# Attention kernel: the new keys' probabilities of four units turned in one transpose, and four units' outputs gathered in one PSUM bank

## The chip, the cores and the metric

The kernel runs on the 8 cores of one Trainium2 chip, each with its own four of the 32 sequences and no talk between them. The time is that of one execution on the device, in microseconds, of the slowest core. The engines named here are TensorE (PE, with its weight loads as PEld), VectorE (DVE), ScalarE (ACT), GpSimd (POOL) and SyncE (SP), which issues most DMAs.

## What is computed

A residual stream x (32 sequences of 32 tokens, width 512) goes through three small adapted linear layers and then one attention layer with a paged cache. The attention is what the change touches:

```python
q = rope(rmsnorm(x @ Wq.T)); k = rope(rmsnorm(x @ Wk.T)); v = x @ Wv.T    # 32 query heads, 8 key heads, D = 128
k_all = concat([k_cache[pages], k], axis=1)                               # 512 cached keys, then 32 new ones
v_all = concat([v_cache[pages], v], axis=1)
scores = einsum("bqhd,bkhd->bhqk", q, k_all) * D ** -0.5                  # keys and values repeated for 4 query heads each
scores = where(valid, scores, -1e30)                                      # cached keys from cache_seqlens on are masked
o = einsum("bhqk,bkhd->bqhd", softmax(scores), v_all)
x = x + o.reshape(b, s, 4096) @ Wo.T
```

All of it is in fp32 or, for scores and the output projection, as three float32r products of high and low halves.

## The kernel before, in words

A core's four sequences and eight key heads make 32 units (UNITS); a unit s is one sequence and one key head, s = 8 b + k. Its queries are 32 tokens x 4 heads = 128 columns, its keys 512 cached and 32 new, 544 (KEYS). All engines have an order written out by hand, with semaphores between them; every engine works through its own list in order.

PE runs, for s from 3 to 31: scores(s), turn_p(s-2), values(s-3), turn_k(s+2) (lines 1012 to 1022). All matmuls stand at the helper's line 823 in the profile.
- scores(s): 6 float32r matmuls of queries and keys into the one pair of score banks, 0 and 1. It waits for the new keys to be placed, for k_lo of its unit, and for the reduction of the unit before (max_done), which frees the banks.
- turn_p(s) (line 966): 5 transposes of 128 columns of the probabilities pr: four of cached keys into bank PT_A, one with the 32 new keys and 96 columns of zeros into PT_B. It waits for normalise(s).
- values(s): 5 fp32 matmuls (two records each in the profile) of v_buf and the turned probabilities pt into the first 128 columns of O_BANK. The fifth uses the new values with zeros in the other partitions.
- turn_k(s) (line 938): 4 transposes of the cached keys, which arrive token by token.
- at s = 8 also add_residual: 4 fp32 matmuls (8 records) that put x into SUM_BANK, in which the output projection is then accumulated. After the loop add_output(c), 32 steps of three 512-column matmuls, begins between the last units.

ScalarE, for each s: split_k_high(s+1) (line 486, the high half of the turned keys), copy_pt(s-2) (line 504, 640 columns out of PSUM), o_high(s-3) (line 510, the high half of the unit's output, 128 columns), exponentials(s) (line 495). VectorE, for each s from 7 on: split_k_low(s+1) (line 757), reduce(s) (line 721: mask added, minimum taken), normalise(s-1) (lines 731 and 733: reciprocal of the sum, product with 544 columns), o_low(s-3) (line 739). In units 4 to 6 reduce(s) stands before split_k_low(s+1). In units 5 and 6 some last work on the queries stands in the loop too. POOL places the new keys and splits weights, and gathers the cache rows by indirect DMA; SP loads weights, waiting for proj_done and later for pv_done before it reuses a buffer, and moves new values from v_tok into v_buf (line 293).

Of the kernel before, what the change touches and what calls it, by code (L numbers as in the profile page):

```python
# [31 lines left out]
KCH = -(-KEYS // P)  # L32
KPAD = KCH * P
# [44 lines left out]
def build(nc, a, out):  # L78
    with ExitStack() as ctx:
# [27 lines left out]


# [8 lines left out]
        def place(name, shape, dt=F32):  # L117
# [11 lines left out]
        pr = place("pr", [2, KPAD])  # L129
        pt = place("pt", [2, KPAD])  # L130
# [10 lines left out]
        keys[0], v_buf[0] = place("k_buf0", [VCH, HK * HD]), place("v_buf0", [KCH, HK * HD])  # L141
        second = at[0]
        keys[1], v_buf[1] = place("k_buf1", [VCH, HK * HD]), place("v_buf1", [KCH, HK * HD])
# [27 lines left out]
        PROJ = [m % 4 for m in range(NPRO - 4)] + [O_BANK, SUM_BANK, O_BANK, 3]  # L171
        TURN = [(PT_A, PT_B)[n % 2] for n in range(KB + QB - 2)] + [SUM_BANK] * 2
# [30 lines left out]
        v_padded, pr_padded, mask_done, kn_lo_done, kn_placed, kt_done = (  # L203
            sem("v_padded"), sem("pr_padded"), sem("mask_done"), sem("kn_lo_done"), sem("kn_placed"), sem("kt_done"))
# [68 lines left out]
        @block.sync  # L273
        def _(sp):
            sp.dma_start(ids[:], a["ids"]).then_inc(ids_in, 16)
            sp.dma_start(x_t[:], a["x_t"]).then_inc(x_in, 16)
            sp.dma_start(w0b[:], a["l0_b"]).then_inc(w0b_in, 16)
            sp.dma_start(w0a[:], a["l0_a"]).then_inc(w0a_in, 16)

            sp.dma_start(w2b[0:R2], a["l2_b"]).then_inc(w2b_in, 16)  # L280
            sp.dma_start(w2a[:], a["l2_a"]).then_inc(w2a_in, 16)
            sp.dma_start(norm_w[:], a["norms"]).then_inc(norm_in, 16)

            sp.wait_ge(exp_in[0], 16 * B)
            sp.dma_start(w2[:], a["l2_w"]).then_inc(w2_in, 16)

            def load_new_values(b):
                sp.wait_ge(v_copied, VB)
                sp.wait_ge(v_padded, b % 2 + 1)
                if b >= 2:  # L290

                    sp.wait_ge(pv_done, HK * (b - 1))
                sp.dma_start(v_buf[b % 2][0:S, VCH], v_tok[S * b:S * (b + 1)]).then_inc(vn_in[b], 16)

            for m in range(NPRO + OB):
                if m == WRING:

                    sp.wait_ge(l1_done, 1)
                elif NPRO <= m < NPRO + WRING:

                    sp.wait_ge(pv_done, (HK // 2, HK - 1, SPLIT_FROM - 3, SPLIT_FROM - 1)[m - NPRO])
                old = m - (WRING if m >= NPRO else 2 * WRING)
                if 0 <= old < NPRO:

                    sp.wait_ge(proj_done, old + 1)
                elif old >= NPRO:

                    for c in range(KC * (old - NPRO + 1) - 2, KC * (old - NPRO + 1)):
                        w_low_ready(sp, c)
                sp.dma_start(block_home(m), a["l3_w"][m]).then_inc(block_ready(m)[0], 16)  # L310
                if m == NPRO - 1:
                    load_new_values(0)
                    load_new_values(1)
                if m == NPRO + 1:
                    load_new_values(2)
                    load_new_values(3)

            for h in range(2):
                cols = slice(DM // 2 * h, DM // 2 * (h + 1))
                sp.wait_ge(y_copied, h + 1)  # L320
                sp.dma_start(out[:, cols], out_sb[:, cols]).then_inc(out_stored, 16)
            sp.wait_ge(out_stored, 32)
# [3 lines left out]
        def _(pool):  # L326
# [9 lines left out]
            nc.gpsimd.memset(v_buf[0][:, VCH], 0.0).then_inc(v_padded, 1)  # L336
# [5 lines left out]
            def gather_values(b):  # L342
                gather(v_buf[b % 2][:, 0:VCH].rearrange("p c n -> p (c n)"), a["v_rows"], kv_idx[:, b:b + 1], v_in[b])
# [22 lines left out]
            nc.gpsimd.memset(v_buf[1][:, VCH], 0.0).then_inc(v_padded, 1)  # L366
# [54 lines left out]
        def _(act):  # L421
# [66 lines left out]
            def exponentials(s):  # L488
                act.wait_ge(max_done, s + 1)
                if s >= 2:  # L490

                    act.wait_ge(p_turned, s - 1)
                else:
                    act.wait_ge(pr_padded, 1)
# [4 lines left out]
            def copy_pt(s):  # L499

                act.wait_ge(p_turned, s + 1)
                if s >= 2:
                    act.wait_ge(pv_done, s - 1)
                nc.scalar.copy(pt[:, s % 2],  # L504
                               ps[:, PT_A:PT_B + 1].rearrange("p b n -> p (b n)")[:, 0:KPAD]).then_inc(pt_copied, 1)

            def o_high(s):

                act.wait_ge(pv_done, s + 1)
                nc.scalar.copy(unit(qo_hi, s), ps[:, O_BANK, 0:P]).then_inc(o_hi_done, 1)  # L510
# [38 lines left out]
            for s in range(3, UNITS + 3):  # L549
# [8 lines left out]
                o_high(s - 3)  # L558
# [6 lines left out]
            for h in range(2):  # L565
                cols = slice(DM // 2 * h, DM // 2 * (h + 1))
                nc.scalar.copy(out_sb[:, cols], ps[:, SUM_BANK, cols]).then_inc(y_copied, 1)  # L567

        @block.vector
        def _(dve):  # L570
# [156 lines left out]
            def normalise(s):  # L727
# [5 lines left out]
                nc.vector.tensor_scalar(pr[:, p, 0:KEYS], pr[:, p, 0:KEYS], row_inv[:, p:p + 1], None,  # L733
                                        ALU.mult).then_inc(p_normed, 1)

            def o_low(s):

                dve.wait_ge(o_hi_done, s + 1)
                nc.vector.tensor_tensor(unit(qo_lo, s), ps[:, O_BANK, 0:P], unit(qo_hi, s).bitcast(F32),
                                        ALU.subtract).then_inc(o_lo_done, 1)  # L740
# [21 lines left out]
            nc.vector.memset(pr[:, :, KEYS:KPAD], 0.0).then_inc(pr_padded, 1)  # L762
# [33 lines left out]
            for s in range(3, UNITS + 3):  # L796
# [14 lines left out]
                o_low(s - 3)  # L811
# [9 lines left out]
        def _(pe):  # L821
# [134 lines left out]
            def turn_p(s):  # L956
# [7 lines left out]
                for c in range(KCH):  # L964
                    o = ps[:, PT_A, tile(c)] if c < VCH else ps[:, PT_B, 0:P]
                    ins = nc.tensor.transpose(o, pr[:, s % 2, tile(c)], ident)  # L966
                ins.then_inc(p_turned, 1)

            def values(s):
                b, k = s // HK, s % HK  # L970
                if k == 0:
                    pe.wait_ge(v_in[b], 16)
                    pe.wait_ge(vn_in[b], 16)
                pe.wait_ge(pt_copied, s + 1)
                if s == 0:

                    pe.wait_ge(roped, KB + 7)
                else:

                    pe.wait_ge(o_lo_done, s)  # L980
                for c in range(KCH):
                    ins = mm(ps[:, O_BANK, 0:P], v_buf[b % 2][:, c, tile(k)], pt[:, s % 2, tile(c)],
                             c == 0, c == KCH - 1)
                ins.then_inc(pv_done, 1)

# [4 lines left out]
            def add_output(c):  # L990

                q, h = c // KC, c % KC
                if h == 0:
                    pe.wait_ge(o_lo_done, HK * (B - 1) + q + 1)
                w_low_ready(pe, c)
                for n, (o, w) in enumerate(((qo_hi, w_hi), (qo_hi, w_lo), (qo_lo, w_hi))):
                    ins = mm(ps[:, SUM_BANK], o[:, q, :, h], w[:, q % 2, chunk(h)], False, c == HQ - 1 and n == 2)
# [14 lines left out]
            for s in range(3, UNITS):  # L1012
# [89 lines left out]
```

## Time and profile before

| | us |
|---|---|
| median of 3 runs | 204.05 (204.0 to 204.07) |
| the profiled execution | 204.38 |
| its span on the slowest core, core 7 | 202.6 |
| the spans of all cores | 199.3 to 202.6 |
| PE, PEld busy | 181.7 (90%), 149.9 (74%) |
| DVE, ACT, POOL busy | 125.6 (62%), 115.3 (57%), 59.6 (29%) |
| granted PE clock | 1.0 on every core |

The first 75 us are the three small layers and the projections, the next 100 us the loop over units, the last 24 us the rest of the output projection. Matmul records overlap: the difference between two starts is what one costs in a row of many, and a record's own length is longer.

### The profile page before, as it was taken

To read this page: it belongs to the slowest core of one execution; us is meant where nothing else is said; L and a number is where in the kernel's file an instruction comes from. 1 tells how busy PE (TensorE), PEld (TensorE's weight loads), DVE (VectorE), ACT (ScalarE), POOL (GpSimd) and SP (SyncE) were. 2 spreads that over 40 slices of the span, in tenths; PEclk is the share of its full clock that TensorE was granted. 3 is DMA by queue.
4 is the path that set the end of the run, shared out by engine and by line. 5 is a ranking of instruction groups with operands and counts; after the bars stand their busy time and mean duration, and the time that the engine had idled before them with its cause. 6 is when DMAs were issued, how large, how long until landed. Compare 5 with 4: busy or idle time off the path is not lost.

```text
span 202.6 us, 3468 instructions; the slowest of 8 cores (199.3 to 202.6 us)
## 1 busy us (share of the span) xinstructions
PE 181.7 (90%) x1156; PEld 149.9 (74%) x1156; DVE 125.6 (62%) x342; ACT 115.3 (57%) x307; POOL 59.6 (29%) x119
## 2 busy tenths in 40 slices
PE   4430989999997999999999999999999999999993
PEld 3420248444442556699999999999999999999993
DVE  1061024191499689999886787877877786247770
ACT  2006010352456477788876777777778776548761
POOL 4760010001122244470401524440366440002220
PEclk9999999999999999999999999999999999999999
DMA  3999899999999947978698895517324934006501
GB/s 75 298 314 309 255 281 311 335 340 346 303 315 327 349 117 256 265 309 294 218 291 281 264 336 188 236 26 265 152 97 136 353 70 183 3 0 205 209 0 52
DMA packets 6768, 45.41 MB, mean 224 GB/s; under 512 B 960, under 2 KB 1472, under 8 KB 2912
## 3 DMA queue, kind: packets, MB, share of 16 engines
q1 hardware_dynamic: 4416, 24.13, 36.6%
q0 software_dynamic: 2192, 20.97, 30.7%
q8 instruction: 9, 0.15, 0.3%
q10 hardware_dynamic: 144, 0.10, 0.2%
q14 instruction: 7, 0.06, 0.1%
HBM read 44.41 MB, written 0.26 MB: 221 GB/s over the span
## 4 chain that ended last, share of the span: by engine, by line
PE 72%; DMA 21%; issue 2%; POOL 1%; DVE 1%; ACT 1%; ACTq 0%; DVEq 0%
PE ps L823 56%; DMA w_in<-in_l_w 14%; PE ps L966 8%; PE ps L938 7%; DMA w_exp<-in_l_w,e_idx 7%; POOL w_exp L328 1%; PE ps L919 1%; DMA ids<-in_ids 1%; DVE sm L721 1%; ACT pr L495 0%; ACT k_hi L486 0%; PE ps L857 0%; DVE x_t L618 0%; ACT l_tok L439 0%; ACT r_out L567 0%
## 5 line engine op out<-in xcount | busy, mean ns | idle before, releaser
L823 PE MATMUL ps<-pt,v_buf 128*128 128x128 f32 x320 | 41.0, 275 | 0.0
L823 PEld LDWEIGHTS ps<-pt,v_buf 128*128 128x128 f32 x320 | 38.2, 192 | 0.2 <-issue 0.2
L757 DVE TENSOR_TENSOR k_lo<-ps,k_hi 128x512 fp32r<-128x512 f32 x32 | 22.1, 690 | 16.5 <-ACT k_hi L486 16.5
L823 PE MATMUL ps<-w_in,x_t 128*128 128x512 f32 x64 | 29.1, 594 | 1.4 <-DMA w_in<-in_l_w 1.4
L504 ACT COPY pt<-ps 128x640 f32<-128x640 f32 x32 | 22.2, 692 | 9.5 <-PE ps L966 9.5
L263 POOL TENSOR_TENSOR w_lo<-w_in,w_hi 128x512 fp32r<-128x512 f32 x11 | 14.5, 1320 | 38.7 <-ACT w_hi L521 27.8
L495 ACT ACTIVATE pr<-sm,sm_min 128x544 f32<-128x544 f32 x32 | 24.1, 753 | 0.1
L453 ACT ACTIVATE sq_out<-ps 128x128 f32<-128x128 f32 x40 | 11.1, 278 | 22.8 <-PE ps L823 21.8
L721 DVE CUSTOM_DVE_ANT_0 sm<-ps,mask 128x544 f32<-128x544 f32 x32 | 22.9, 716 | 1.0 <-issue 0.5
L966 PE MATMUL ps<-consts_sb,pr 128*128 128x128 f32 x160 | 22.7, 272 | 0.0
L823 PE MATMUL ps<-k_hi,qo_hi 128*128 128x288 f32 x64 | 21.7, 339 | 0.8 <-DVE sm_min L721 0.7
L823 PEld LDWEIGHTS ps<-w_in,x_t 128*128 128x128 f32 x64 | 11.5, 190 | 13.3 <-issue 11.0
L938 PE MATMUL ps<-consts_sb,k_buf 128*128 128x128 f32 x128 | 19.1, 273 | 0.0
L486 ACT CAST k_hi<-ps 128x512 fp32r<-128x512 f32 x32 | 18.4, 574 | 0.9 <-PE ps L938 0.7
L823 PE MATMUL ps<-k_lo,qo_hi 128*128 128x288 f32 x64 | 18.5, 289 | 0.0
L966 PEld LDWEIGHTS ps<-consts_sb,pr 128*128 128x128 f32 x160 | 18.3, 140 | 0.2
L823 PE MATMUL ps<-k_hi,qo_lo 128*128 128x288 f32 x64 | 18.4, 287 | 0.0
L510 ACT CAST qo_hi<-ps 128x128 fp32r<-128x128 f32 x32 | 8.5, 266 | 14.6 <-PE ps L823 14.6
L733 DVE TENSOR_SCALAR pr<-pr,row_inv 128x544 f32<-128x544 f32 x32 | 16.1, 503 | 1.1
L938 PEld LDWEIGHTS ps<-consts_sb,k_buf 128*128 128x128 f32 x128 | 15.0, 141 | 1.2 <-DVE k_lo L757 0.6
L263 DVE TENSOR_TENSOR w_lo<-w_in,w_hi 128x512 fp32r<-128x512 f32 x21 | 13.3, 693 | 3.6 <-ACT w_hi L521 3.6
L521 ACT CAST w_hi<-w_in 128x512 fp32r<-128x512 f32 x24 | 13.1, 618 | 3.8 <-PE ps L823 3.8
(102 smaller groups left out, 319.6 us busy)
## 6 DMA issues: line engine op xcount, KB each, us to landing
w_in<-in_l_w SPq DMA_DIRECT2D x16, 1024.0 KB, 11.3
w_more<-in_l_w SPq DMA_DIRECT2D x4, 1024.0 KB, 22.6
w<-in_l_w SPq DMA_DIRECT2D x1, 1024.0 KB, 8.4
v_buf<-v_tok SPq DMA_DIRECT2D x4, 128.0 KB, 15.3
w2a<-in_l_a SPq DMA_DIRECT2D x1, 320.0 KB, 6.7
x_t<-in_x_t SPq DMA_DIRECT2D x1, 256.0 KB, 2.8
w0b<-in_l_b SPq DMA_DIRECT2D x1, 256.0 KB, 5.4
w0a<-in_l_a SPq DMA_DIRECT2D x1, 256.0 KB, 5.8
```

The costliest lines, as they stand in the source:

```text
L263: ops.tensor_tensor(w_lo[:, q % 2, chunk(part)], w_in[:, (NPRO + q) % WRING, chunk(part)], w_hi[:, q % 2, chunk(part)].bitcast(F32), ALU.s ...
L453: nc.scalar.activation(sq_out[:], ps[:, PROJ[m], tile(h)], ACT.Square, accum_out=stat[:, n % 2, SQ, h:h + 1]).then_inc(sq_done, 1)
L486: nc.scalar.copy(k_hi[:, s % 2, 0:L], ps[:, KT_BANK[s]]).then_inc(k_hi_done, 1)
L495: nc.scalar.activation(pr[:, s % 2, 0:KEYS], sm[:, s % 2], ACT.Exp, bias=sm_min[:, s % 2:s % 2 + 1], scale=-1.0, accum_out=row_sum[:, s % ...
L504: nc.scalar.copy(pt[:, s % 2], ps[:, PT_A:PT_B + 1].rearrange("p b n -> p (b n)")[:, 0:KPAD]).then_inc(pt_copied, 1)
L521: nc.scalar.copy(w_hi[:, q % 2, chunk(part)], w_in[:, m % WRING, chunk(part)]).then_inc(w_hi_done, 1)
L721: nc.vector.tensor_tensor_reduce(out=sm[:, p], in0=ps[:, 0:2].rearrange("p b n -> p (b n)")[:, SC:SC + KEYS], in1=mask[:, b % 2], scale=-S ...
L733: nc.vector.tensor_scalar(pr[:, p, 0:KEYS], pr[:, p, 0:KEYS], row_inv[:, p:p + 1], None, ALU.mult).then_inc(p_normed, 1)
L757: nc.vector.tensor_tensor(k_lo[:, s % 2, 0:L], ps[:, KT_BANK[s]], k_hi[:, s % 2, 0:L].bitcast(F32), ALU.subtract).then_inc(k_lo_done, 1)
L823: return nc.tensor.matmul(o, lhsT, rhs, start=start, stop=stop)
L938: ins = nc.tensor.transpose(ps[:, KT_BANK[s], tile(c)], k_buf[b][:, c, tile(k)], ident)
L966: ins = nc.tensor.transpose(o, pr[:, s % 2, tile(c)], ident)
```

## The change

For the new keys, four units (GROUP = 128 / 32) are put side by side. normalise(s) writes the 512 probabilities of cached keys back to pr and the 32 of new keys into pr_new, at 32 columns for each unit of the group. When the fourth unit is there, one transpose turns pr_new into PT_B, and copy_new(g) brings it to pt_new with the new keys of unit u at partitions 32 u to 32 u + 31. turn_p is left with 4 transposes and copy_pt with 512 columns.

The outputs of a group share one PSUM bank, 128 columns each, and groups alternate between O_BANK and SUM_BANK. values(s) has 4 products of cached values; after those of the fourth unit follow 4 products for the new keys of the whole group, one for each unit, with v_new, which holds a unit's new values at its own 32 partitions and zeros at the others. o_high and o_low are done once a group, on 512 columns, behind group_done. v_new is filled by 4 DMAs a sequence instead of one; those of the first two sequences also wait for 11 projections. The output projection and the residual go to bank 2, and add_residual moves from unit 8 to behind the loop.

The diff, cut to its core (empty lines, and places that only follow a renamed bank or a dropped memset, are left out):

```diff
--- before.py
+++ after.py
@@ -29,8 +29,7 @@
 KEYS = L + S
-KCH = -(-KEYS // P)
-KPAD = KCH * P
+GROUP = P // S
@@ -105,6 +104,8 @@
+        v_new = sb("v_new", [2, HK // GROUP, GROUP, HD])
@@ -126,8 +127,8 @@
         mask = place("mask", [2, KEYS])
-        pr = place("pr", [2, KPAD])
-        pt = place("pt", [2, KPAD])
+        pr, pr_new = place("pr", [2, KEYS]), place("pr_new", [2, P])
+        pt, pt_new = place("pt", [2, L]), place("pt_new", [2, P])
@@ -138,9 +139,9 @@
         first = at[0]
-        keys[0], v_buf[0] = place("k_buf0", [VCH, HK * HD]), place("v_buf0", [KCH, HK * HD])
+        keys[0], v_buf[0] = place("k_buf0", [VCH, HK * HD]), place("v_buf0", [VCH, HK * HD])
         second = at[0]
-        keys[1], v_buf[1] = place("k_buf1", [VCH, HK * HD]), place("v_buf1", [KCH, HK * HD])
+        keys[1], v_buf[1] = place("k_buf1", [VCH, HK * HD]), place("v_buf1", [VCH, HK * HD])
@@ -169,6 +170,8 @@
         PROJ = [m % 4 for m in range(NPRO - 4)] + [O_BANK, SUM_BANK, O_BANK, 3]
+        GROUP_BANK = [(O_BANK, SUM_BANK)[g % 2] for g in range(UNITS // GROUP)]
+        Y_BANK = 2
@@ -200,8 +203,9 @@
         qk_turned, qk_stored, v_copied = sem("qk_turned"), sem("qk_stored"), sem("v_copied")
-        v_padded, pr_padded, mask_done, kn_lo_done, kn_placed, kt_done = (
-            sem("v_padded"), sem("pr_padded"), sem("mask_done"), sem("kn_lo_done"), sem("kn_placed"), sem("kt_done"))
+        v_padded, mask_done, kn_lo_done, kn_placed, kt_done = (
+            sem("v_padded"), sem("mask_done"), sem("kn_lo_done"), sem("kn_placed"), sem("kt_done"))
+        new_turned, new_copied, group_done = sem("new_turned"), sem("new_copied"), sem("group_done")
@@ -240,6 +244,11 @@
+        def group(ap, g):
+            h = g % (HK // GROUP)
+            return ap[:, GROUP * h:GROUP * (h + 1), seq(GROUP * g // HK)].rearrange("p k t h -> p k (t h)")
@@ -285,12 +294,12 @@
             def load_new_values(b):
-                sp.wait_ge(v_copied, VB)
-                sp.wait_ge(v_padded, b % 2 + 1)
...
-                    sp.wait_ge(pv_done, HK * (b - 1))
-                sp.dma_start(v_buf[b % 2][0:S, VCH], v_tok[S * b:S * (b + 1)]).then_inc(vn_in[b], 16)
+                    sp.wait_ge(group_done, HK // GROUP * (b - 1))
+                for u in range(GROUP):
+                    sp.dma_start(v_new[seq(u), b % 2, :, u],
+                                 v_tok[seq(b)].rearrange("p (g u d) -> p g u d", u=GROUP, d=HD)[:, :, u]).then_inc(vn_in[b], 16)
@@ -309,6 +318,9 @@
                 if m == NPRO - 1:
+                    sp.wait_ge(v_padded, 1)
+                    sp.wait_ge(v_copied, VB)
+                    sp.wait_ge(proj_done, NPRO - 1)
@@ -333,14 +345,14 @@
                     gather(w_exp[:, b, kcs].rearrange("p k n -> p (k n)"), a[table], e_idx[:, b:b + 1], exp_in[h])
-            nc.gpsimd.memset(v_buf[0][:, VCH], 0.0).then_inc(v_padded, 1)
+            nc.gpsimd.memset(v_new[:].rearrange("p b g u d -> p (b g u d)"), 0.0).then_inc(v_padded, 1)
...
             def gather_values(b):
-                gather(v_buf[b % 2][:, 0:VCH].rearrange("p c n -> p (c n)"), a["v_rows"], kv_idx[:, b:b + 1], v_in[b])
+                gather(v_buf[b % 2][:].rearrange("p c n -> p (c n)"), a["v_rows"], kv_idx[:, b:b + 1], v_in[b])
@@ -501,13 +510,19 @@
                     act.wait_ge(pv_done, s - 1)
-                nc.scalar.copy(pt[:, s % 2],
-                               ps[:, PT_A:PT_B + 1].rearrange("p b n -> p (b n)")[:, 0:KPAD]).then_inc(pt_copied, 1)
-            def o_high(s):
-                act.wait_ge(pv_done, s + 1)
-                nc.scalar.copy(unit(qo_hi, s), ps[:, O_BANK, 0:P]).then_inc(o_hi_done, 1)
+                nc.scalar.copy(pt[:, s % 2], ps[:, PT_A]).then_inc(pt_copied, 1)
+            def copy_new(g):
+                act.wait_ge(new_turned, g + 1)
+                if g >= 2:
+                    act.wait_ge(group_done, g - 1)
+                nc.scalar.copy(pt_new[:, g % 2], ps[:, PT_B, 0:P]).then_inc(new_copied, 1)
+            def o_high(g):
+                act.wait_ge(group_done, g + 1)
+                nc.scalar.copy(group(qo_hi, g), ps[:, GROUP_BANK[g]].rearrange("p (k n) -> p k n", k=GROUP)).then_inc(o_hi_done, 1)
@@ -555,7 +570,10 @@
                     copy_pt(s - 2)
-                o_high(s - 3)
+                    if (s - 2) % GROUP == GROUP - 1:
+                        copy_new((s - 2) // GROUP)
+                if (s - 3) % GROUP == GROUP - 1:
+                    o_high((s - 3) // GROUP)
@@ -730,14 +748,19 @@
                 dve.wait_ge(sums_inverted, s + 1)
-                nc.vector.tensor_scalar(pr[:, p, 0:KEYS], pr[:, p, 0:KEYS], row_inv[:, p:p + 1], None,
+                g, u = s // GROUP, s % GROUP
+                if g >= 2 and u == 0:
+                    dve.wait_ge(new_turned, g - 1)
+                nc.vector.tensor_scalar(pr_new[:, g % 2, seq(u)], pr[:, p, L:KEYS], row_inv[:, p:p + 1], None, ALU.mult)
+                nc.vector.tensor_scalar(pr[:, p, 0:L], pr[:, p, 0:L], row_inv[:, p:p + 1], None,
...
-            def o_low(s):
-                dve.wait_ge(o_hi_done, s + 1)
-                nc.vector.tensor_tensor(unit(qo_lo, s), ps[:, O_BANK, 0:P], unit(qo_hi, s).bitcast(F32),
-                                        ALU.subtract).then_inc(o_lo_done, 1)
+            def o_low(g):
+                dve.wait_ge(o_hi_done, g + 1)
+                nc.vector.tensor_tensor(group(qo_lo, g), ps[:, GROUP_BANK[g]].rearrange("p (k n) -> p k n", k=GROUP),
+                                        group(qo_hi, g).bitcast(F32), ALU.subtract).then_inc(o_lo_done, 1)
@@ -808,7 +830,8 @@
                     normalise(s - 1)
-                o_low(s - 3)
+                if (s - 3) % GROUP == GROUP - 1:
+                    o_low((s - 3) // GROUP)
@@ -900,9 +923,8 @@
-                pe.wait_ge(q_lo_done, QB)
                 for oc in range(KC):
-                    mm(ps[:, SUM_BANK, tile(oc)], x3_t[:, oc], ident, oc == 0, False)
+                    mm(ps[:, Y_BANK, tile(oc)], x3_t[:, oc], ident, oc == 0, False)
@@ -961,27 +983,45 @@
                     pe.wait_ge(pt_copied, s)
-                for c in range(KCH):
-                    o = ps[:, PT_A, tile(c)] if c < VCH else ps[:, PT_B, 0:P]
-                    ins = nc.tensor.transpose(o, pr[:, s % 2, tile(c)], ident)
+                for c in range(VCH):
+                    ins = nc.tensor.transpose(ps[:, PT_A, tile(c)], pr[:, s % 2, tile(c)], ident)
                 ins.then_inc(p_turned, 1)
+                g, u = s // GROUP, s % GROUP
+                if u == GROUP - 1:
+                    if g:
+                        pe.wait_ge(new_copied, g)
+                    nc.tensor.transpose(ps[:, PT_B, 0:P], pr_new[:, g % 2], ident).then_inc(new_turned, 1)
...
                     pe.wait_ge(v_in[b], 16)
-                    pe.wait_ge(vn_in[b], 16)
                 pe.wait_ge(pt_copied, s + 1)
-                if s == 0:
-                    pe.wait_ge(roped, KB + 7)
-                else:
-                    pe.wait_ge(o_lo_done, s)
-                for c in range(KCH):
-                    ins = mm(ps[:, O_BANK, 0:P], v_buf[b % 2][:, c, tile(k)], pt[:, s % 2, tile(c)],
-                             c == 0, c == KCH - 1)
+                g, u = s // GROUP, s % GROUP
+                o = ps[:, GROUP_BANK[g]]
+                if u == 0:
+                    if g == 0:
+                        pe.wait_ge(roped, KB + 7)
+                    elif g == 1:
+                        pe.wait_ge(q_lo_done, QB)
+                    else:
+                        pe.wait_ge(o_lo_done, g - 1)
+                for c in range(VCH):
+                    ins = mm(o[:, tile(u)], v_buf[b % 2][:, c, tile(k)], pt[:, s % 2, tile(c)],
+                             u == 0 and c == 0, False)
                 ins.then_inc(pv_done, 1)
+                if u == GROUP - 1:
+                    pe.wait_ge(vn_in[b], 16 * GROUP)
+                    pe.wait_ge(new_copied, g + 1)
+                    for j in range(GROUP):
+                        ins = mm(o[:, tile(j)], v_new[:, b % 2, g % (HK // GROUP), j], pt_new[:, g % 2],
+                                 False, j == GROUP - 1)
+                    ins.then_inc(group_done, 1)
@@ -991,10 +1031,10 @@
                 if h == 0:
-                    pe.wait_ge(o_lo_done, HK * (B - 1) + q + 1)
+                    pe.wait_ge(o_lo_done, (HK * (B - 1) + q) // GROUP + 1)
...
                 for n, (o, w) in enumerate(((qo_hi, w_hi), (qo_hi, w_lo), (qo_lo, w_hi))):
-                    ins = mm(ps[:, SUM_BANK], o[:, q, :, h], w[:, q % 2, chunk(h)], False, c == HQ - 1 and n == 2)
+                    ins = mm(ps[:, Y_BANK], o[:, q, :, h], w[:, q % 2, chunk(h)], False, c == HQ - 1 and n == 2)
@@ -1020,9 +1060,8 @@
                     turn_k(s + 2)
-                if s == HK:
-                    add_residual()
+            add_residual()
...
             values(UNITS - 3)
```

## Rows read from the trace of the kernel before

**Rows 1.** The page's chain that ended last, by engine.
```profile
PE 72%; DMA 21%; issue 2%; POOL 1%; DVE 1%; ACT 1%; ACTq 0%; DVEq 0%
```

**Rows 2.** Windows: stretch, length, busy (records) of PE, PEld, DVE, ACT, POOL, clock.
```profile
96.49:109.27 12.78, 12.78 (x116) 12.78 (x114) 10.28 (x29) 9.25 (x22) 2.90 (x11) 1.00 0.82 284
...
109.27:166.33 57.06, 57.06 (x503) 57.06 (x502) 42.50 (x121) 43.48 (x101) 24.93 (x59) 1.00 0.55 192
...
169.17:178.69 9.52, 9.52 (x70) 9.13 (x71) 3.52 (x11) 4.49 (x11) 0.00 (x0) 1.00 0.06 23
...
20.00:40.00 20.00, 18.50 (x106) 10.25 (x107) 3.89 (x17) 2.60 (x12) 0.95 (x1) 1.00 0.96 292
```

**Rows 3.** Timeline of one unit: start, us, engine, line, operation, idle before.
```profile
123.54 0.38 PE L823 MATMUL ps<-k_hi,qo_hi 128*128 128x288 f32 x1
123.54 0.75 ACT L495 ACTIVATE pr<-sm,sm_min 128x544 f32<-128x544 f32 x1
...
124.29 0.57 ACT L486 CAST k_hi<-ps 128x512 fp32r<-128x512 f32 x1
...
124.37 0.71 PE L966 MATMUL ps<-consts_sb,pr 128*128 128x128 f32 x5
...
124.89 0.69 DVE L757 TENSOR_TENSOR k_lo<-ps,k_hi 128x512 fp32r<-128x512 f32 x1 [0.71 <-ACT k_hi L486]
124.91 1.28 PE L823 MATMUL ps<-pt,v_buf 128*128 128x128 f32 x10
125.11 0.70 ACT L504 COPY pt<-ps 128x640 f32<-128x640 f32 x1 [0.25 <-PE ps L966]
125.50 0.71 DVE L721 CUSTOM_DVE_ANT_0 sm<-ps,mask 128x544 f32<-128x544 f32 x1
...
126.03 0.60 PE L938 MATMUL ps<-consts_sb,k_buf 128*128 128x128 f32 x4
126.14 0.08 DVE L721 DVE_READ_ACCUMULATOR2_ANT sm_min<- 128x1 f32 x1
...
126.23 0.27 ACT L510 CAST qo_hi<-ps 128x128 fp32r<-128x128 f32 x1 [0.42 <-PE ps L823]
126.34 0.50 DVE L733 TENSOR_SCALAR pr<-pr,row_inv 128x544 f32<-128x544 f32 x1
...
126.39 0.38 PE L823 MATMUL ps<-k_hi,qo_hi 128*128 128x288 f32 x1
126.39 0.75 ACT L495 ACTIVATE pr<-sm,sm_min 128x544 f32<-128x544 f32 x1
```

**Rows 4.** Timeline at the last unit, where no keys are turned.
```profile
168.94 0.08 DVE L721 DVE_READ_ACCUMULATOR2_ANT sm_min<- 128x1 f32 x1
...
169.17 0.37 PE L823 MATMUL ps<-k_hi,qo_hi 128*128 128x288 f32 x1 [0.17 <-DVE sm_min L721]
```

**Rows 5.** Groups by line, 109.27 to 166.33 us: busy, mean ns.
```profile
L504 ACT COPY pt<-ps 128x640 f32<-128x640 f32 x20 | 13.9, 693 | 5.1 <-PE ps L966 5.1
...
L510 ACT CAST qo_hi<-ps 128x128 fp32r<-128x128 f32 x21 | 5.6, 266 | 8.9 <-PE ps L823 8.9
...
L739 DVE TENSOR_TENSOR qo_lo<-ps,qo_hi 128x128 fp32r<-128x128 f32 x20 | 5.7, 284 | 0.5 <-ACT qo_hi L510 0.5
L731 DVE RECIPROCAL row_inv<-row_sum 128x1 f32<-128x1 f32 x20 | 3.2, 158 | 0.0
```

**Rows 6.** Tile v_tok, timelines of PE and SP: issues and landing.
```profile
L293 SPq DMA_DIRECT2D v_buf<-v_tok x4: 513/540/609, 48.8 to 134.8; - x4
...
DMA to landing us min/median/max: 2.3/15.3/27.5
...
77.54 0.70 PE L823 MATMUL ps<-k_hi,qo_hi 128*128 128x288 f32 x1
...
99.63 0.33 SPq L310 DMA_DIRECT2D w_in<-in_l_w  x1
```

More of the change, by code:

```diff
@@ L365, in _ @@
             pool.wait_ge(l1_done, 1)
-            nc.gpsimd.memset(v_buf[1][:, VCH], 0.0).then_inc(v_padded, 1)
             pool.wait_ge(idx_ready, 3)
@@ L492, in exponentials @@
                     act.wait_ge(p_turned, s - 1)
-                else:
-                    act.wait_ge(pr_padded, 1)
                 nc.scalar.activation(pr[:, s % 2, 0:KEYS], sm[:, s % 2], ACT.Exp,
@@ L566, in _ @@
                 cols = slice(DM // 2 * h, DM // 2 * (h + 1))
-                nc.scalar.copy(out_sb[:, cols], ps[:, SUM_BANK, cols]).then_inc(y_copied, 1)
+                nc.scalar.copy(out_sb[:, cols], ps[:, Y_BANK, cols]).then_inc(y_copied, 1)
         @block.vector
@@ L761, in _ @@
             nc.vector.memset(mask[:, :, L:KEYS], 0.0)
-            nc.vector.memset(pr[:, :, KEYS:KPAD], 0.0).then_inc(pr_padded, 1)
             scale_rotated(0)
@@ L972, in values @@
                     pe.wait_ge(v_in[b], 16)
-                    pe.wait_ge(vn_in[b], 16)
                 pe.wait_ge(pt_copied, s + 1)
-                if s == 0:
-                    pe.wait_ge(roped, KB + 7)
-                else:
-                    pe.wait_ge(o_lo_done, s)
-                for c in range(KCH):
-                    ins = mm(ps[:, O_BANK, 0:P], v_buf[b % 2][:, c, tile(k)], pt[:, s % 2, tile(c)],
-                             c == 0, c == KCH - 1)
-                ins.then_inc(pv_done, 1)
+                g, u = s // GROUP, s % GROUP
[10 more added lines that the diff above has]
+                             u == 0 and c == 0, False)
+                ins.then_inc(pv_done, 1)
+                if u == GROUP - 1:
[5 more added lines that the diff above has]
+                    ins.then_inc(group_done, 1)
             for m in range(NPRO - 2):
```

## Prediction

> **What bounds the kernel now.** I read the page's busy list and chain first, then the windows of the attention loop, then the timeline of one unit, then the place at the last unit where TensorE (PE) waits. The chain of waits is 72% PE [rows 1], and the loop over 32 units fills the stretch up to 178 us. From 109.27 to 166.33 us there are 20 identical iterations of 2.853 us (57.06 / 20), in which PE is busy all the time [rows 2]. So PE is the engine to beat there; the question is how much shorter a unit can become before another limit takes over.
>
> One iteration s issues on PE: scores(s), the turn of the probabilities of unit s-2, values(s-3), the turn of the keys of unit s+2. By the starts in the timeline [rows 3] these take 0.83, 0.54 (5 transposes), 1.12 (10 matmul records, two for each of 5 fp32 products) and 0.36 us: 2.85. A transposition thus costs 0.54 / 5 = 0.108 us and a matmul record 0.112.
>
> Beside it runs **a ring over ScalarE and VectorE**, set by the order of the instructions on ScalarE: split_k_high(s+1), copy_pt(s-2), o_high(s-3), exponentials(s). exp(s-1) starts at 123.54; k_hi(s+1) stands behind it (124.29, +0.75); k_lo(s+1) on VectorE needs it (124.89, +0.60); reduce(s) is queued behind k_lo (125.50, +0.61) and its minimum is out at 126.14 + 0.08 = 126.22 (+0.72) [rows 3]; exp(s) could start 0.04 later, which is what a hand-over between engines takes in the same rows (k_hi's end, 124.86, to k_lo; the values' end, 126.19, to o_high, 126.23). That is R = 0.75 + 0.60 + 0.61 + 0.72 + 0.04 = 2.72 us a unit, against 2.853 for PE. Now it starts at 126.39, held by o_high, which started at 126.23 when the values of its unit were done [rows 3]. scores(s+1) must also wait for that minimum, since the scores have one pair of banks: where the turn of a key is missing (units 30 to 31) PE does stop for it, starting at 169.17, 0.15 after the minimum's 169.02 [rows 4]. The ring is 0.13 us a unit behind PE as the limit, hidden.
>
> **The change part by part.** I call the iteration in which the fourth unit of a group has its values (s = 6, 10, ... 30) heavy and the three others light.
>
> *PE, light.* One transposition and two records fewer: 2.85 - 0.11 - 0.22 = 2.52 us; the light one that also turns the new keys of the group takes 2.63.
>
> *PE, heavy.* Four transposes, 8 records of the cache and 4 products of new keys, 8 records: 2.85 - 0.11 + 6 x 0.112 = 3.41 us. A group is 2 x 2.52 + 2.63 + 3.41 = 11.08, against 4 x 2.853 = 11.41: PE alone would gain 0.33 us a group, all of it the three transposes; the products are as many as before (40 records).
>
> *Where the light gain goes.* 2.52 and 2.63 are under R, and the change takes nothing out of the ring: exp still has 544 columns, k_hi, k_lo and reduce are as they were. copy_pt shrinks, but it lies between k_hi's end and the minimum: from 125.11 with at most 0.69 us, done by 125.8, while the minimum comes at 126.22 [rows 3]; the copy of the turned new keys (128 columns, 0.27 by the nearest row [rows 5]) fits behind it. So a light unit takes 2.72, not 2.52.
>
> *Heavy unit.* exp(s) stands behind o_high(g) on ScalarE, and o_high(g) now waits for all 16 records: scores 0.83, transposes 0.43, then 1.28 for the first ten records to be out (124.91 to 126.19) plus 6 x 0.112, and 0.04 to o_high's start: 3.25 us after the scores began. It copies 512 columns in 0.57 (as k_hi [rows 3]), and exp starts at its end less the 0.10 by which back-to-back ScalarE instructions overlap (o_high 126.23 + 0.27 against exp 126.39): X = 3.72 us. PE itself goes on at 3.41 to scores(s+1), but exp(s+1), (s+2), (s+3) follow exp(s) by R each, and scores(s+4) starts with the minimum that releases exp(s+3), 0.11 after that exp: a group takes X + 3R + 0.11 = 3.72 + 8.16 + 0.11 = 11.99 us. That is 0.58 more than 11.41. In every group PE stands idle some 0.9 us.
>
> The copy's own cost falls: four of 0.266 become one of 0.57 [rows 3, 5], 0.49 us a group less of ScalarE. The Trainium skill (VectorE: DVE Perf Modes, "The TRN2 errata") says that ScalarE and VectorE pay a fixed cost per instruction, so that one large tile is cheaper than many small ones; by its table the four 128-column copies take 1.00 us and the one of 512 takes 0.57. The trace agrees. I take nothing for the 0.49, because ScalarE waits in each unit and what counts is where the one long copy stands: ahead of an exp that used to wait for 0.27 us of copy and now waits for 0.57 and for six more records.
>
> *VectorE.* normalise gets one more instruction on 32 columns, not in the trace. Bounds: below by 0.158 (reciprocal, 1 column), above by 0.284 (128 columns) [rows 5]; I take 0.16. It delays the normalised probabilities from 0.62 after the minimum (126.34 + 0.50) to at most 0.90; the transposes start 0.15 + 0.83 = 0.98 after it, so it is hidden, with 0.1 to 0.2 to spare. Where that cover fails in a heavy unit, it adds to X: up to 0.1 a group. o_low(g), 512 columns, 0.69 as k_lo [rows 3], starts at 3.85 and ends at 4.54, before k_lo of the next unit can start (3.72 + 1.35 = 5.07): hidden.
>
> *Other parts.* The new values go in by 4 queue entries a sequence, issued when 11 projections are done (about 78 us, 0.54 us an issue, so the first sequence's by 80); SP's next issue is at 99.6, so nothing is held up behind the new wait there. They are needed at about 98.6. Landing took 2.3 to 27.5 us [rows 6]: I take 0, with 9 us as the upper end. One memset on POOL of 2048 columns for two of 1024, and the lost memset of pr on VectorE, lie in the first 45 us, where transfers of weights, 21% of the span, make the chain [rows 1]: 0. The masks, softmax sums and all loads of the output weights keep their places.
>
> **Sum**, against the profiled execution (204.38 us; its slowest core spans 202.6):
> - Iterations 4 and 5, up to 96.49 us, now two of 2.85 = 5.70: PE would need 2.52 + 2.63 = 5.15. Here reduce is ahead of k_lo on VectorE, so the ring is not closed in that order. I take -0.4, bounds -0.55 and 0.
> - Units 6 to 10 (96.49 to 109.27, 12.78 us [rows 2]): heavy with a turn of queries, 4 x 0.108 = 0.44 us, in it: 11.99 + 0.44 = 12.43, and the residual's 8 records no longer stand in the loop: -0.35.
> - Five groups from 10 to 30: 5 x 0.58 = +2.9.
> - scores(30) to scores(31): no turn of a key; PE is free at 3.07 instead of 2.84: +0.23.
> - scores(31) to the end of the last values (9.52 us [rows 2]), packed: the residual comes in (8 records, +0.90), 2 transposes (-0.22) and 6 records of units 28 to 30 (-0.67) go, unit 31 has 16 records instead of 10 (+0.67): +0.68. From there to the end nothing changes.
>
> -0.4 - 0.35 + 2.9 + 0.23 + 0.68 = +3.06: 207.4 in a profiled execution. That one lies 0.33 above the median of the runs, so I forecast **207.1 us**. Bounds: R by 0.05 either way over 18 light units (0.9), the long copy up to 0.67 instead of 0.57 (+0.6; the copies of 640 columns take 0.693 [rows 5]), the head and tail 0.4: 205.7 to 208.9.
>
> **Rivals.**
> *PE remains the limit (faster).* If the ring can run at 2.52 us, for instance because k_hi gets ahead of the end of exp, each unit follows PE: 24 transposes of 0.108, -2.6, 201.4 us. For it: PE is busy for 57.06 of 57.06 us, its weight loads too [rows 2]. The Trainium skill (Perfetto Trace Analysis, "Identifying Performance Opportunities") says to work on the most-contended engine, judged for TensorE by the busy share of its weight loads; by that rule this change is well aimed. Against: the ring's links are rows of a dependency each, with 0.03 us or less between them, and PE already stops for it where it has 0.36 less to do. It decides from R = 2.72 - 3.0 / 18 = 2.55 down: there the change breaks even. Chance 0.17.
> *Break even.* R between 2.54 and 2.58. Chance 0.07.
> *Slower still.* The new values land late: if they take the longest landing, 27.5 us from 80 us, values of group 0 wait about 9 us: 216. Or the small instruction and the long copy are both at their upper bounds, 0.2 a group, +1.2: 208.2, in the forecast's range. Chance of the former 0.03.
> *A slower PE clock through the idle time.* The granted clock was 1.00 from 20 to 40 us where PE was busy 18.5 of 20 and its weight loads 10.25 [rows 2]; the new gaps are smaller. I give it no chance of its own.
>
> **How the numbers follow.** Forecast 0.73, its own range 205.7 to 208.9. The range is 204.2 to 209.2: it leaves out most of the faster case (0.16) and the late values (0.03). A measurement of this kernel can tell 0.2%, 0.4 us. Slower: 0.73 + 0.03 = 0.76; same 0.07; faster 0.17.
>
> **What the profile will show.** Right: PE waits for sm_min in three of four units, 0.6, 0.2 and 0.1 us; starts of scores 3.4, 3.1, 2.7, 2.7 us apart, 11.99 a group; exp behind a 0.57 us copy that starts 3.25 after the scores; k_hi still idle-free behind exp. Wrong: light units at 2.52 (the ring is shorter), a heavy one with exp before the copy's end, PE waiting for pr (normalise too late), or PE waiting on v_new at about 98 us.

## The result and the profile after

The changed kernel takes 206.33 us (median of 4 runs, 205.95 to 206.81) against 204.03: ratio 1.013, interval 1.010 to 1.016. Measured again on another chip, beside some of the experiments below, it took 206.07 against 202.87: 1.015, interval 1.0124 to 1.0176. It is slower, by 2.3 and 3.2 us. A chip also has a slower state, with a lower granted clock on the cores of one die or both, so the times compared here are medians of fast executions alone; of exp_first, copy_next and bank_only there was only one each, and their whole times decide nothing.

The profiled execution took 205.95 us; its slowest core, again core 7, spans 204.1. First the page's busy time:

```profile
PE 182.1 (89%) x1132; PEld 147.7 (72%) x1132; DVE 129.2 (63%) x349; ACT 110.8 (54%) x291; POOL 58.8 (29%) x118
```

The 24 matmul records fewer are the transposes saved, and ScalarE is 4.5 us less busy (115.3 before); VectorE is 3.6 us busier (125.6 before), chiefly by normalise's second instruction. PE and ScalarE have less to do, and the time grew. The windows say where. Their columns are those of [rows 2]; the stretches run from scores(6) to scores(10), from there to scores(30), to scores(31), to the end of the last values, and to the end:

```profile
94.91:107.36 12.45, 12.05 (x105) 11.58 (x103) 10.34 (x30) 8.31 (x20) 2.69 (x11) 1.00 0.97 291
107.36:167.28 59.92, 57.94 (x488) 55.81 (x486) 44.61 (x127) 40.80 (x91) 24.65 (x59) 1.00 0.65 190
167.28:170.23 2.95, 2.95 (x28) 2.95 (x27) 2.28 (x8) 1.78 (x4) 0.00 (x0) 1.00 0.75 197
170.23:180.26 10.03, 10.03 (x80) 9.84 (x78) 3.19 (x10) 3.98 (x9) 0.00 (x0) 1.00 0.13 50
180.26:204.10 23.84, 20.81 (x90) 20.49 (x88) 14.03 (x22) 14.35 (x27) 4.30 (x3) 0.98 0.35 99
```

The 20 iterations from scores(10) on take 59.92 us instead of 57.06 [rows 2], 11.98 a group instead of 11.41, and PE's busy time leaves 1.98 us of them, 0.40 a group. By the starts of its work PE loses more, 11.98 - 11.08 = 0.90 us a group: a matmul's record is longer than what it costs in a row of many, and covers part of the gap behind it. The timeline of one group of units shows how (its columns are those of [rows 3]). Only the rows that answer to [rows 3] stand here, from the heavy unit's scores on:

```profile
119.34 0.37 PE L846 MATMUL ps<-k_hi,qo_hi 128*128 128x288 f32 x1
...
120.60 1.06 PE L846 MATMUL ps<-pt,v_buf 128*128 128x128 f32 x8
...
121.50 1.06 PE L846 MATMUL ps<-pt_new,v_new 128*128 128x128 f32 x8
121.82 0.08 DVE L739 DVE_READ_ACCUMULATOR2_ANT sm_min<- 128x1 f32 x1
...
122.59 0.59 ACT L525 CAST qo_hi<-ps 128x512 fp32r<-128x512 f32 x1 [1.20 <-PE ps L846]
...
122.74 0.38 PE L846 MATMUL ps<-k_hi,qo_hi 128*128 128x288 f32 x1
...
123.07 0.75 ACT L504 ACTIVATE pr<-sm,sm_min 128x544 f32<-128x544 f32 x1
...
123.81 0.57 ACT L497 CAST k_hi<-ps 128x512 fp32r<-128x512 f32 x1
...
124.42 0.69 DVE L780 TENSOR_TENSOR k_lo<-ps,k_hi 128x512 fp32r<-128x512 f32 x1 [0.52 <-ACT k_hi L497]
...
125.03 0.71 DVE L739 CUSTOM_DVE_ANT_0 sm<-ps,mask 128x544 f32<-128x544 f32 x1
125.67 0.08 DVE L739 DVE_READ_ACCUMULATOR2_ANT sm_min<- 128x1 f32 x1
...
125.79 0.75 ACT L504 ACTIVATE pr<-sm,sm_min 128x544 f32<-128x544 f32 x1 [0.91 <-DVE sm_min L739]
...
125.90 0.37 PE L846 MATMUL ps<-k_hi,qo_hi 128*128 128x288 f32 x1 [0.39 <-DVE sm_min L739]
...
128.50 0.75 ACT L504 ACTIVATE pr<-sm,sm_min 128x544 f32<-128x544 f32 x1 [0.55 <-DVE sm_min L739]
...
128.61 0.38 PE L846 MATMUL ps<-k_hi,qo_hi 128*128 128x288 f32 x1
...
131.21 0.75 ACT L504 ACTIVATE pr<-sm,sm_min 128x544 f32<-128x544 f32 x1 [0.38 <-DVE sm_min L739]
...
131.32 0.37 PE L846 MATMUL ps<-k_hi,qo_hi 128*128 128x288 f32 x1
```

The minimum of the heavy unit is out at 121.90, yet its exp starts at 123.07: behind the long copy, which itself waited 1.20 us for the 16 records. From that exp on, k_hi, k_lo, reduce and the next exp follow each other without a gap in each round (the first, whole: 123.07, 123.81, 124.42, 125.03, 125.79), 2.72, 2.71 and 2.71 us a round, and each of the next three scores starts 0.11 us after an exp. Scores are 3.40, 3.16, 2.71 and 2.71 us apart.

### The profile page after: what moved, and what is told of

Its sections match the earlier page's. It is cut to its first block, busy times and chain, and to the rows that moved or that the text cites. A ratio compares the mean times of both kernels' runs of the same rounds, so it can differ in the third digit from the quotient of the medians.

```text
span 204.1 us, 3409 instructions; the slowest of 8 cores (203.3 to 204.1 us)
## 1 busy us (share of the span) xinstructions
PE 182.1 (89%) x1132; PEld 147.7 (72%) x1132; DVE 129.2 (63%) x349; ACT 110.8 (54%) x291; POOL 58.8 (29%) x118
## 4 chain that ended last, share of the span: by engine, by line
PE 45%; ACT 4%; issue 4%; DVE 4%; ACTq 0%
PE ps L846 36%; PE ps L987 5%; PE ps L960 3%; ACT pr L504 2%; DVE sm L739 2%; ACT k_hi L497 2%; DVE k_lo L780 1%; PE ps L994 0%; DVE r_out L717 0%; PE ps L941 0%; ACT r_out L585 0%; ACTq L78 0%; DVE pr_new L755 0%; DVE pr L756 0%; DVE sm_min L739 0%
## 5 line engine op out<-in xcount | busy, mean ns | idle before, releaser
L846 PE MATMUL ps<-pt,v_buf 128*128 128x128 f32 x256 | 33.8, 275 | 0.0
L846 PEld LDWEIGHTS ps<-pt,v_buf 128*128 128x128 f32 x256 | 31.2, 192 | 0.0
L513 ACT COPY pt<-ps 128x512 f32<-128x512 f32 x32 | 18.8, 587 | 8.6 <-PE ps L987 8.6
L987 PE MATMUL ps<-consts_sb,pr 128*128 128x128 f32 x128 | 19.3, 273 | 0.0
L846 PEld LDWEIGHTS ps<-k_hi,qo_hi 128*128 128x128 f32 x64 | 12.0, 188 | 7.2 <-issue 5.3
L756 DVE TENSOR_SCALAR pr<-pr,row_inv 128x512 f32<-128x512 f32 x32 | 15.9, 495 | 0.0
L373 POOL CAST k_hi<-kn_hi 128x32 fp32r<-128x32 f32 x32 | 7.1, 223 | 27.3 <-PE ps L846 19.6
```

The costliest lines, as they stand in the source:

```text
L513: nc.scalar.copy(pt[:, s % 2], ps[:, PT_A]).then_inc(pt_copied, 1)
L756: nc.vector.tensor_scalar(pr[:, p, 0:L], pr[:, p, 0:L], row_inv[:, p:p + 1], None, ALU.mult).then_inc(p_normed, 1)
L846: return nc.tensor.matmul(o, lhsT, rhs, start=start, stop=stop)
L987: ins = nc.tensor.transpose(ps[:, PT_A, tile(c)], pr[:, s % 2, tile(c)], ident)
```

## The experiments

My theory: PE's gain is lost to the order of ScalarE's instructions. k_hi stands behind exp, which closes a ring of 2.72 us that a lighter PE unit cannot follow, and exp stands behind the long, late copy, which starts the ring 1 us late once a group. The rivals: PE is still the limit; or the cost lies in the work itself, a shared bank, late products or a 512-column copy, whatever its place.

Each time is compared with the kernel before on the same chip. exp_first, copy_next, k_first_after and bank_only ran on a chip on which the kernel before took 209.25 us. In the trace of exp_first there, PE's granted clock was 0.86 of full speed, between the levels of 1.2 and 2.4 GHz on average, while the projections' weights came in, and 1.00 in the loop (same columns, core 0):

```profile
45.00:70.00 25.00, 24.90 (x66) 11.66 (x65) 14.08 (x35) 11.42 (x47) 4.08 (x8) 0.86 0.96 336
...
100.00:180.00 80.00, 80.00 (x673) 78.23 (x671) 58.48 (x168) 54.70 (x119) 26.59 (x70) 1.00 0.60 193
```

So the distances of the scores in the loop can be compared between chips, whole times cannot.

**exp_first: exp ahead of the long copy.**

```diff
+                if s < UNITS:
+                    exponentials(s)
                 if (s - 3) % GROUP == GROUP - 1:
                     o_high((s - 3) // GROUP)
-                if s < UNITS:
-                    exponentials(s)
```

> The changed kernel with one swap on ScalarE: exponentials(s) ahead of o_high(g). Theory (the order of ScalarE's queue opens the gap: exp stands behind the long copy, and the ring exp, k_hi, k_lo, reduce is longer than PE's light unit): exp of the heavy unit starts 2.6 us after its scores instead of 3.7, the copy then delays only k_hi, and a group takes 11.35 us instead of 11.98: six groups, -3.5 to -3.8 us, about 202.6. Rival (the cost lies in the work itself: products that come late, a 512-column copy, a shared bank): the swap gives nothing or under 0.1 us a group, 206.

Measured: 207.67 us in one execution, against 209.25; the changed kernel is 1.3 to 1.5% slower than the kernel before on the other two chips. So the loss seems to be gone, and what shows it is the distances. The timeline of PE and the instructions around the long copy (core 0):

```profile
121.84 0.37 PE L846 MATMUL ps<-k_hi,qo_hi 128*128 128x288 f32 x1
...
124.44 0.75 ACT L504 ACTIVATE pr<-sm,sm_min 128x544 f32<-128x544 f32 x1 [0.55 <-DVE sm_min L739]
...
125.19 0.56 ACT L525 CAST qo_hi<-ps 128x512 fp32r<-128x512 f32 x1
...
125.25 0.38 PE L846 MATMUL ps<-k_hi,qo_hi 128*128 128x288 f32 x1
...
125.66 0.59 ACT L497 CAST k_hi<-ps 128x512 fp32r<-128x512 f32 x1
...
125.79 0.69 DVE L762 TENSOR_TENSOR qo_lo<-ps,qo_hi 128x512 fp32r<-128x512 f32 x1 [0.63 <-ACT qo_hi L525]
...
126.40 0.68 DVE L780 TENSOR_TENSOR k_lo<-ps,k_hi 128x512 fp32r<-128x512 f32 x1
...
127.86 0.37 PE L846 MATMUL ps<-k_hi,qo_hi 128*128 128x288 f32 x1
```

exp starts 2.60 us after its scores, as expected. Scores are 3.41, 2.61, 2.71, 2.72 us apart, a group takes 11.45 us; I expected 11.35. The tenth that is missing is on VectorE: k_hi ends at 126.25, but k_lo starts at 126.40, behind the long subtraction o_low. That the same copy and the same products cost 0.53 us a group less in another place speaks against the work itself.

**copy_next: the long copy and its subtraction one iteration later.**

```diff
                 if s + 1 < UNITS:
                     split_k_high(s + 1)
+                if s > 4 and (s - 4) % GROUP == GROUP - 1:
+                    o_high((s - 4) // GROUP)
...
-                if (s - 3) % GROUP == GROUP - 1:
-                    o_high((s - 3) // GROUP)
```

(and o_low likewise on VectorE, behind normalise)

> The changed kernel with o_high(g) and o_low(g) moved into the next iteration: the long copy behind k_hi(s+2) and ahead of copy_pt, its subtraction behind normalise. Theory: the copy is out of the ring altogether; a heavy unit is held only by the turn of its key (k_hi at 3.63), a group takes 11.15 us, -0.83 against 11.98, PE waits under 0.1 us a unit: about 201.3, faster than both kernels. Rival (ring no limit, cost in the work itself): 206.

Measured: 208.61 us in one execution, against 209.25. Scores are 3.41, 2.52, 2.58, 2.71 us apart in most groups, 11.22 where I expected 11.15; in two the third distance is 2.83. In those VectorE also computes a sequence's mask (units 7 and 15), now behind o_low and ahead of k_lo: on core 0, o_low starts at 127.19, the mask at 127.79, and k_lo at 128.18, though k_hi has been out since 127.88. The whole time is 0.3% under the kernel before where 201.3 us meant 1.3%; this expectation missed, and one execution doesn't tell this kernel from exp_first. The last light unit stays at 2.71, the ring: moving the copy away doesn't open it.

**k_first_after and k_first_rep: k_hi ahead of exp.** The one edit of the ring itself, with the long copy left where the change put it:

```diff
-                if s + 1 < UNITS:
-                    split_k_high(s + 1)
+                if s == 3:
+                    split_k_high(4)
...
+                if s + 2 < UNITS:
+                    split_k_high(s + 2)
                 if s < UNITS:
                     exponentials(s)
```

> The changed kernel with split_k_high(s+2) ahead of exponentials(s) on ScalarE, the long copy still ahead of both. Theory: k_hi no longer stands behind exp, so there is no ring; each unit runs at PE's own pace, light 2.52, heavy 3.41, a group 11.08 us: -0.9 a group, about 200.9. Rival (the late long copy alone is the cost, whatever the order of k_hi and exp): exp still waits for the copy, a group stays near 12, 206.

> The changed kernel with split_k_high(s+2) ahead of exponentials(s), again. Theory: groups of 11.10 us (3.42, 2.54, 2.51, 2.63), 2.2% under the changed kernel (5.3 us of 6 groups and a little at the head), 1.2% under the kernel before. Rival (the first reading was of a good run): within 0.3% of the kernel before.

Measured: 205.80 against 209.25 us on the first chip (ratio of the runs 0.988, interval 0.978 to 0.998), and 200.72 against 202.87 on a second (0.9896, 0.9874 to 0.9917), where the changed kernel took 206.07. This is 5.4 us under the changed kernel and faster than both. The starts of the scores and ScalarE's order in a group (k_first_rep, core 1):

```profile
120.14 0.59 ACT L525 CAST qo_hi<-ps 128x512 fp32r<-128x512 f32 x1 [1.18 <-PE ps L848]
120.30 0.38 PE L848 MATMUL ps<-k_hi,qo_hi 128*128 128x288 f32 x1
120.63 0.59 ACT L497 CAST k_hi<-ps 128x512 fp32r<-128x512 f32 x1
...
121.11 0.76 ACT L504 ACTIVATE pr<-sm,sm_min 128x544 f32<-128x544 f32 x1
...
122.84 0.37 PE L848 MATMUL ps<-k_hi,qo_hi 128*128 128x288 f32 x1
...
123.11 0.59 ACT L497 CAST k_hi<-ps 128x512 fp32r<-128x512 f32 x1 [0.68 <-PE ps L962]
...
125.34 0.38 PE L848 MATMUL ps<-k_hi,qo_hi 128*128 128x288 f32 x1
...
127.97 0.38 PE L848 MATMUL ps<-k_hi,qo_hi 128*128 128x288 f32 x1
...
131.39 0.38 PE L848 MATMUL ps<-k_hi,qo_hi 128*128 128x288 f32 x1
```

2.54, 2.50, 2.63 and 3.42: 11.09 us a group, what the prediction worked out for PE alone (11.08). With the shared bank, the late products and the 512-column copy all still there, that leaves nothing for a cost of the work itself. k_hi now waits for PE's turn of the key and not for an exp. exp is still behind the long copy, at 121.11, 0.8 us after the next scores began, later than in the changed kernel, and it costs nothing: nothing that PE waits for hangs on it. That settles the rival of the late copy: it hurts only through the ring.

**k_first_before: the same edit on the kernel before.**

> The kernel before with the same swap, split_k_high(s+2) ahead of exponentials(s). Theory (PE's 2.853 us a unit was the limit there, the ring of 2.72 hidden): units stay at 2.85, no change within 0.3%. Rival (the ring, or exp behind the unit's small copy, was already the limit of the kernel before): units get shorter and the time falls by up to 0.1 us x 24 = 2.4 us.

Measured: 202.41 against 202.87 us, ratio 0.9968 (0.995 to 0.9986). Units stay at 2.85 in the loop, so the ring was not the limit there. The small gain is at the last unit (core 7), which has no key to turn on PE and was held by the ring in the kernel before, 2.84 us after the unit ahead of it [rows 2, 4]:

```profile
164.33 0.38 PE L825 MATMUL ps<-k_hi,qo_hi 128*128 128x288 f32 x1
166.74 0.38 PE L825 MATMUL ps<-k_hi,qo_hi 128*128 128x288 f32 x1
```

2.41 us, 0.43 less, out of the 0.46 measured (0.3 to 1.0 by the interval). So of the 2.16 us by which k_first_rep beats the kernel before, some 1.7 are the change's own gain, set free.

**ring_longer2: the ring of the kernel before made longer.** A memset stands ahead of reduce on VectorE and gives PE nothing to do. It writes r_out, which the turns of the queries have read by then (the wait at s = 7). A first form, ring_longer, with two memsets of 192 columns of a tensor of their own, didn't fit into SBUF and has no time.

```diff
+                if s == 7:
+                    dve.wait_ge(qk_turned, KB + QB)
+                if 6 < s < UNITS:
+                    nc.vector.memset(r_out[:, 1, 0:384], 0.0)
                 if s < 4 or 6 < s < UNITS:
                     reduce(s)
```

> The kernel before with one memset of 384 columns, of a buffer that is free by then, on VectorE ahead of reduce(s) for s from 7 on. It lengthens the ring by A, 0.3 to 0.45 us by the 0.218 of a memset of 192 columns, and gives PE nothing to do. Theory (ring 2.72, hidden by 0.13 us a unit behind PE's 2.853): a unit takes 2.72 + A, the time rises by A - 0.13 in each of some 24 units, 4 to 7.5 us. Rival 1 (PE alone sets the pace): no change. Rival 2 (the ring is already the limit): A in each unit, 7 to 10.5 us.

Measured: 208.26 against 202.89 us, 1.0265 (1.0238 to 1.0292), +5.4. In the timeline (core 3):

```profile
120.86 0.37 PE L827 MATMUL ps<-k_hi,qo_hi 128*128 128x288 f32 x1
...
122.09 0.69 DVE L757 TENSOR_TENSOR k_lo<-ps,k_hi 128x512 fp32r<-128x512 f32 x1 [0.57 <-ACT k_hi L486]
...
122.81 0.38 DVE L806 MEMSET r_out<- 128x384 f32 x1
...
123.11 0.66 DVE L721 CUSTOM_DVE_ANT_0 sm<-ps,mask 128x544 f32<-128x544 f32 x1
...
123.70 0.08 DVE L721 DVE_READ_ACCUMULATOR2_ANT sm_min<- 128x1 f32 x1
...
123.81 0.75 ACT L495 ACTIVATE pr<-sm,sm_min 128x544 f32<-128x544 f32 x1
...
123.93 0.37 PE L827 MATMUL ps<-k_hi,qo_hi 128*128 128x288 f32 x1
```

From k_lo's start to the minimum it is now 123.78 - 122.09 = 1.69 us, against 126.22 - 124.89 = 1.33 [rows 3]: A = 0.36. Units are 3.07 us apart (120.86 to 123.93), and 2.72 + 0.36 = 3.08. A unit grew by 0.21, 0.15 less than A: that is the slack behind which the ring was hidden, read as 0.13 in the prediction.

**bank_only and bank_rep: one part of the change alone.** The kernel before with four outputs in a bank and one o_high and o_low a group, the residual in bank 2 behind the loop, but its 5 transposes and 5 products a unit (the edit is the change's own for these functions, with `act.wait_ge(pv_done, GROUP * (g + 1))` in o_high).

> The kernel before with one part of the change: outputs of four units share a bank, o_high and o_low once a group on 512 columns, residual moved; still 5 transposes and 5 products a unit. Theory: exp of the fourth unit starts at 0.83 + 0.54 + 1.28 + 0.04 + 0.47 = 3.16 us, a group takes 3.16 + 3 x 2.72 + 0.11 = 11.43 us, as much as PE needs (11.41): 204.0, within 0.5 of the kernel before. Rival (the long copy or the shared bank is what costs the changed kernel its time): 206 or more.

> The shared bank alone on the kernel before, again, on another chip. Theory as it stands after the first reading: the fourth unit's exp starts 0.3 us late behind the long copy, the second scores after it wait, and PE at 2.85 a unit never gets that back: groups of 11.70 us (2.85, 3.15, 2.85, 2.85), 6 x 0.3, +1.5 to +1.8 us over the kernel before. Rival (a reading of that chip): no difference from the kernel before.

Measured: 209.08 us in one execution, against 209.25, which shows no loss; on another chip 204.04 against 202.89, 1.0077 (1.0047 to 1.0106), which does. That is 1.15 us where I expected 1.5 to 1.8; the last unit follows in 2.44 us instead of 2.84 (bank_rep, core 0), which gives back 0.4. My first expectation was wrong in its group of 11.43 us. The timeline of the group (bank_only, core 7) shows the step that it left out:

```profile
132.93 0.38 PE L833 MATMUL ps<-k_hi,qo_hi 128*128 128x288 f32 x1
...
135.62 0.59 ACT L518 CAST qo_hi<-ps 128x512 fp32r<-128x512 f32 x1 [0.42 <-PE ps L833]
...
135.78 0.38 PE L833 MATMUL ps<-k_hi,qo_hi 128*128 128x288 f32 x1
136.10 0.76 ACT L503 ACTIVATE pr<-sm,sm_min 128x544 f32<-128x544 f32 x1
...
138.70 0.08 DVE L730 DVE_READ_ACCUMULATOR2_ANT sm_min<- 128x1 f32 x1
...
138.93 0.37 PE L833 MATMUL ps<-k_hi,qo_hi 128*128 128x288 f32 x1
...
141.77 0.38 PE L833 MATMUL ps<-k_hi,qo_hi 128*128 128x288 f32 x1
```

exp starts where I put it (3.17 after its scores at 132.93), and the scores after the next start 3.15 us after the ones ahead (135.78 to 138.93). But I had let the ring make up for that over the following units. It does catch up; PE, which needs 2.85 a unit itself, never does. A group takes 11.70 us, not 11.43: where two limits are close, a delay in one is a loss for the other as soon as they touch.

**bank_k_first: the same with k_hi ahead of exp.** The edit is that of k_first_after.

> The same kernel, shared bank alone, with split_k_high(s+2) ahead of exponentials(s). Theory (the 0.3 us a group comes from exp standing between the long copy and k_hi): k_hi starts at 3.2 instead of 3.9 us, the next minimum is out before PE asks for it, groups are back at PE's 11.41, and with the last unit no longer held by the ring the time is 0 to 0.3% under the kernel before. Rival (the shared bank or the 512-column copy costs by itself): groups stay at 11.70, +0.8%.

Measured: 202.74 against 202.89 us, 0.9991 (0.9975 to 1.0007). All units are 2.85 us apart again: in the loop the shared bank and the long copy cost nothing by themselves. The same swap without the shared bank gave 0.9968 (k_first_before); the 0.2% between the two lies outside these units.

**after_again**, the changed kernel beside k_first_rep and k_first_before:

> The changed kernel once more, beside the other three: 1.3% over the kernel before, as first measured, with groups of 11.98 us (3.41, 3.15, 2.71, 2.71). Every theory expects this; it is there so that the next versions are compared with it on one chip.

Measured: 206.07 us, the ratio given above, with scores 3.40, 3.16, 2.71, 2.71 us apart.

## Why the prediction was right, point by point

- *The limit before.* Right. PE packed at 2.853, a ring of 2.72 behind it: k_first_before leaves the units alone, and ring_longer2 finds the ring at 2.71 (3.07 - 0.36) with a slack of 0.15.
- *A light unit takes the ring's 2.72.* Right: 2.71, 2.71, with exp to exp 2.72, 2.71, 2.71.
- *A heavy unit: exp at X = 3.72, scores at 3.41.* Measured 123.07 - 119.34 = 3.73 and 3.40. The long copy started at 3.25, as worked out, and took 0.588 us where I had taken 0.573, the duration of k_hi. The Trainium skill (VectorE: DVE Perf Modes, "The TRN2 errata") has cycles for ScalarE's reads of PSUM in its table; by them one long copy in the place of four short ones saves, as an estimate, 0.43 us a group. The trace agrees: 4 x 0.266 - 0.588 = 0.48. The saving is real and worthless in this place.
- *A group, 11.99.* Measured 11.98. Five groups: +2.86, forecast +2.9.
- *The head.* scores(6) came 0.43 us earlier relative to scores(2) (10.66 us between them instead of 11.09); forecast -0.4. Units 6 to 10: 12.45 us, forecast 12.43.
- *The last unit and the tail.* +0.11 and +0.51, forecast +0.23 and +0.68. Both terms were too large. The turn of a key was taken at 0.36 us, but a unit without it is 0.44 us shorter in k_first_before (2.85 and 2.41) and 0.45 in the changed kernel (3.40 and 2.95). And in the tail PE's weight loads stood idle for 0.24 us ahead of the last values in the kernel before, a stretch that I had counted as packed on both sides.
- *Covers.* normalise's small instruction took 0.241 us, not the 0.16 taken, but under the 0.284 bound: pr was ready at 126.49, its transposes began at 126.73. The new values landed 8.8 to 13.6 us after their issue, the first four issues being over by about 80, and were first used at 97.5: 4 us to spare. PE never waited for them.
- *What the sum missed.* The terms from scores(2) on are -0.43 - 0.33 + 2.86 + 0.11 + 0.51 = +2.72, and from there to the end -0.07; the two spans differ by only 1.5, because core 7 came to scores(2) at 84.25 us instead of 85.40. In the kernel before that start lies between 82.14 and 85.40 on the eight cores and in the changed one between 83.37 and 84.25, so the slowest core's luck with its weights is worth about a microsecond between two executions (before, core 7 waited once for 1.4 us for a weight's DMA, at 65.78 us; core 3 had no such wait between 40 us and that start). On the second chip the medians differ by 3.2, close to the sum; on the first by 2.3. The forecast of 207.1 us is 0.8 above the median.
- *The rival that PE stays the limit* fell as forecast in this kernel. By the Trainium skill (Perfetto Trace Analysis, "Identifying Performance Opportunities") the most-contended engine is the one to work on; k_first_rep shows what that needed here, since the same change is 1.0% faster than the kernel before once the ring is open (0.3% of it is the swap's own, by k_first_before).

One thing in the prediction would have misled elsewhere: X + 3R + 0.11 takes the ring as the only limit after a heavy unit. It held because PE's light units are shorter than R. bank_only, where they are longer, is where that formula fails.

## What to carry to other kernels

Before shortening the bottleneck engine, walk the ring that closes over the other engines' queues, with its hand-overs, and compare its length with the shortened unit and not with the present one; here 0.13 us of slack was all there was. Work that is batched once in n units gets long and late, and what stands behind it in its queue starts a ring late once a batch: put it behind the instruction that feeds the ring. Where two instructions of one queue serve different consumers (k_hi for the next scores, exp for a transpose two iterations on), the one with the nearer consumer goes first.

## What the hardware showed that I had not expected

Little. The kernel before took 204.03, 209.25, 202.87 and 202.89 us in four measurements; on the chip of the second the granted clock was 0.86 in one stretch ahead of the loop (exp_first, above) and 1.00 in the loop. On VectorE the inserted memset of 384 columns has a row of 0.38 us, and reduce, right behind it, one of 0.66 instead of 0.71 [rows 3]; together they lengthened the ring by 0.36, so the rows of two instructions back to back don't add up to the delay that they make.
